# The last chunk of a gated delta rule step: pairs of joins issued in turn, and the first output projection ahead of the last inverse

## The edit

On TensorE in chunk 7, the projection `o0` moves from behind the output product to the front of the last inverse. The first eight `t64` move from in front of the output product to behind it, and are issued in turn with the second eight `x64`, one of each; the two work on different halves of the array and different banks. VectorE's add of `o0` moves to the front of the last gating. ScalarE does 6 exponentials instead of 10 before it moves the second `x64`, and 10 instead of 6 behind it.

```diff
--- before.py
+++ after.py
@@ -1571,6 +1571,11 @@
                             pe.matmul(out[64:96, to], t.X32[96:128, u, :], t.TTc[96:128, u, :], start=True, stop=True)
                             mm = pe.matmul(banks[5][0:32, to], t.X32[32:64, u, :], t.TTc[32:64, u, :], start=True, stop=True)
                         mm.then_inc(spare_ready, 1)
+                    if scan and c == 7:
+                        moved(pe, "yt0")
+                        moved(pe, "yt1")
+                        since(pe, wo_in, z["wo_in"] + (16 if load_wo else 0))
+                        project("o0", 0)
                     if scan:
                         inverse(c)
                         queries(c)
@@ -1579,13 +1584,6 @@
                     if conv and c in (2, 4, 6):
                         for i in (0, 1) if c == 2 else (2, 3):
                             piece(c // 2, i)
-                    if follow and c == 7:
-                        pe.wait_ge(back_in, z["back_in"] + 16 * NB32)
-                        moved(pe, "y32")
-                        pe.wait_ge(x_moved, z["x_moved"] + 2)
-                        for u in range(8):
-                            mm = t64(banks[5], u)
-                        mm.then_inc(joined, 1)
                     if past and c == 3:
                         turn_y("pyt1", 1, 1)
                     if scan:
@@ -1644,16 +1642,16 @@
                         pe.wait_ge(y_normed, z["y_normed"] + first + 1)
                         for i in range(2):
                             turn_y(f"yt{i}", 0, i)
-                    if scan and c == 7:
-                        moved(pe, "yt0")
-                        moved(pe, "yt1")
-                        since(pe, wo_in, z["wo_in"] + (16 if load_wo else 0))
-                        project("o0", 0)
                     if follow and c == 7:
                         if scan:
                             pe.wait_ge(news_moved, z["news_moved"] + NC)
+                        pe.wait_ge(back_in, z["back_in"] + 16 * NB32)
+                        moved(pe, "y32")
+                        pe.wait_ge(x_moved, z["x_moved"] + 2)
                         for u in range(8):
+                            tm = t64(banks[5], u)
                             mm = x64(banks[3], 8 + u)
+                        tm.then_inc(joined, 1)
                         mm.then_inc(joined, 1)
                     if scan and c == 7:
                         project("o1", 1)
@@ -1839,13 +1837,13 @@
                     if conv and c == 7:
                         act.wait_ge(ngc_ready, z["ngc_ready"] + 1)
                         act.wait_ge(masked, z["masked"] + 1)
-                        exps(0, U // 2).then_inc(G_ready, 1)
-                        act.wait_ge(masked, z["masked"] + 2)
-                        exps(U // 2, U // 2 + 2)
+                        exps(0, U // 2 - 2)
                     if follow and c == 7:
                         move_x64(1, banks[3])
                     if conv and c == 7:
-                        exps(U // 2 + 2, U).then_inc(G_ready, 1)
+                        exps(U // 2 - 2, U // 2).then_inc(G_ready, 1)
+                        act.wait_ge(masked, z["masked"] + 2)
+                        exps(U // 2, U).then_inc(G_ready, 1)
 
         @block.vector
         def _(dve):
@@ -1991,6 +1989,8 @@
                         dve.transpose(t.TTc[:, :, :], t.Tc[:, :, 0:S32]).then_inc(turned, 1)
                     if conv and c == 5:
                         tap(2, 3)
+                    if scan and c == 7:
+                        add("o0", 0, b * L)
                     if scan and c < NC - 1:
                         next_state(c)
                     if scan:
@@ -2018,8 +2018,6 @@
                         guess(t.roots[:, :], t.sums[:, :]).then_inc(guessed, 1)
                     if follow and c == 7:
                         move_t64(0, banks[5])
-                    if scan and c == 7:
-                        add("o0", 0, b * L)
                     if conv and c == 7:
                         tap(3, 3)
```

## What the kernel has to compute

```python
# per head, per chunk j: solve a unit lower triangular system, then scan over chunks
attn = -(kb_j @ k_j.T * decay), strictly lower           # (chunk x chunk)
T    = inverse of (I - attn), row by row
v_corr, k_cd = T @ vb_j, T @ (kb_j * exp(g_j))
for j in chunks:                                         # state st: 128 x 128
    v_new = v_corr - k_cd @ st
    out_j = exp(g) * (q_j @ st) + (q_j @ k_j.T * decay, lower) @ v_new
    st    = st * exp(g_last) + (k_j * exp(g_last - g)).T @ v_new
y = rmsnorm(out * silu(z)) @ W_out                       # summed over the heads
```

## The kernel as it stood

| what | value |
|---|---|
| median of 3 runs | 2802.44 us |
| profiled execution, its own time | 2799.3 us |
| span of the profile | 2797.6 us |
| TensorE busy, all | 2553.6 us (91%) |
| VectorE busy | 1810.9 us (65%) |
| GpSimd busy | 1636.9 us (59%) |
| ScalarE busy | 1513.1 us (54%) |
| output projection (line 1475), 520 matmuls | 244.4 us |
| second joins `t64` (line 1635), 1024 records | 218 ns median each |

### One profiled run, no edit

How to read it: one execution, slowest core, us unless ns; L and a number is a source line. 1 busy time by engine, 2 the same in 40 slices (tenths; PEclk the granted TensorE clock), 3 DMA queues, 4 the chain that set the end, 5 groups by cost and what they waited for, 6 DMA issues and landing times. The chain is left out here.

```text
span 2797.6 us, 50301 instructions
## 1 busy us (share of the span) xinstructions
PE 2553.6 (91%) x18018; PEld 1770.0 (63%) x18018; DVE 1810.9 (65%) x3628; ACT 1513.1 (54%) x3303; POOL 1636.9 (59%) x3447
## 2 busy tenths in 40 slices
PE   6898866799999999999999999999999999997797
PEld 3454643577777777777776777777777777765343
DVE  5674544677777777777677777777777776763233
ACT  4451424466666666666565666666666655652222
POOL 0681433666667666666666666676666666663101
PEclk9998978899999999999999999999999999999899
DMA  1000001111121111111111112111111111110000
GB/s 63 1 1 31 1 15 42 50 43 54 42 70 50 54 58 42 50 43 50 43 50 43 54 39 61 55 54 63 45 50 43 50 43 50 43 54 5 31 8 23
DMA packets 99158, 116.22 MB, mean 42 GB/s; under 512 B 74592, under 2 KB 77536, under 8 KB 90464
## 3 DMA queue, kind: packets, MB, share of 16 engines
q1 hardware_dynamic: 98336, 112.75, 13.0%
q10 hardware_dynamic: 576, 0.26, 0.0%
HBM read 101.20 MB, written 2.88 MB: 37 GB/s over the span
## 5 line engine op out<-in xcount | busy, mean ns | idle before, releaser
L1435 PE MATMUL psum<-x,d_w 128*128 128x512 f32 x1024 | 495.9, 609 | 27.2 <-DVE d_cv L1866 12.5
L1388 POOL TENSOR_TENSOR d_inv<-d_inv,d_prod 128x126 f32<-128x126 f32 (+22 forms) x992 | 364.5, 367 | 77.7
L1384 POOL TENSOR_TENSOR d_prod<-d_inv,d_blk 128x126 f32<-128x126 f32 (+22 forms) x992 | 349.5, 352 | 77.6 <-DVE d_blk L1955 2.3
L1435 PEld LDWEIGHTS psum<-x,d_w 128*128 128x128 f32 x1024 | 188.9, 195 | 173.8 <-issue 136.7
L1697 ACT ACTIVATE d_Und<-psum,d_sc 128x128 f32<-128x128 f32 x448 | 139.7, 364 | 281.3 <-PE psum L1485 281.3
L1901 DVE SCALAR_TENSOR_TENSOR d_rest<-psum,d_mine,d_V 128x128 f32<-128x128 f32 x448 | 136.1, 346 | 206.8 <-PE psum L1544 206.6
L1444 PE MATMUL psum<-d_wz,x 128*128 128x256 f32 x1024 | 268.1, 384 | 0.1
L1866 DVE SCALAR_TENSOR_TENSOR d_cv<-psum,d_taps,d_cv 128x1023 f32<-128x1023 f32 (+2 forms) x192 | 243.6, 1269 | 19.7 <-ACT d_cv L1728 18.4
L1475 PE MATMUL psum<-d_yq,d_wo 128*128 128x512 f32 x520 | 244.4, 603 | 0.8 <-ACT d_yq L1683 0.8
L1913 DVE SCALAR_TENSOR_TENSOR d_S<-d_S,d_mine,psum 128x128 f32<-128x128 f32 x384 | 115.9, 344 | 189.7 <-PE psum L1499 189.7
L1689 ACT ACTIVATE d_z<-psum 128x256 f32<-128x256 f32 x256 | 97.7, 381 | 201.5 <-PE psum L1444 199.9
(11 more groups left out here) (288 smaller groups left out, 5956.2 us busy)
## 6 DMA issues: line engine op xcount, KB each, us to landing
d_G<-rows SPq DMA_DIRECT2D x32, 1024.0 KB, 5.2
d_qe<-rows SPq DMA_DIRECT2D x32, 1024.0 KB, 4.7
d_w<-in_w_heads SPq DMA_DIRECT2D x17, 512.0 KB, 3.7
d_inv<-seed SPq DMA_DIRECT2D x32, 256.0 KB, 2.6
d_TT<-d_TTc SPq DMA_DIRECT2D x128, 64.0 KB, 2.3
d_wz<-in_w_gates SPq DMA_DIRECT2D x16, 256.0 KB, 3.3
d_wo<-in_w_out SPq DMA_DIRECT2D x16, 256.0 KB, 2.6
x<-in_x SPq DMA_DIRECT2D x2, 1024.0 KB, 6.1
```

What stands on the lines that cost most here:

```text
L1384: pool.tensor_tensor(prod, T[:, 0:m, j:j + 1].to_broadcast([P, m, w]), mid(A[:, j, j + 1:], m), ALU.mult).then_inc(solve_step, 1)
L1388: pool.tensor_tensor(T[:, 0:m, j + 1:], T[:, 0:m, j + 1:], prod, ALU.add).then_inc(solve_step, 1)
L1435: mm = pe.matmul(wide[:, j * W:(j + 1) * W], t.w[:, kt, w * P:(w + 1) * P], x[:, kt, b * L + j * W:b * L + (j + 1) * W], start=kt == 0, st ...
```

## Timing with the edit

The kernel needs nearly the same time, 0.23% more.

The change made the kernel slower by about a quarter of a per cent: 2809.02 us (median of 8 runs, 2803.64 to 2810.79) against 2802.28 us for the kernel before beside it. The ratio is 1.0023 with a 95% interval of 1.0014 to 1.0032.

The account below looks back on a forecast made before the run. TensorE was taken to bound the steps, busy 79 of 82 us. The state product starting some 0.2 us later in thirty full steps gives 6 to 7 us more: 2808 us, range 2786 to 2821 us.

Parts of the forecast that it names:

- First: TensorE, chunk 7: o0 needs ScalarE's yT moves and holds TensorE about 1.7 us, so the last inverse starts about 1.55 us later.
- Second: ScalarE from the last inverse on: almost no gap, waits of 0.22 and 0.27 us disappear, first scaled news about 1.05 us later.
- Third: First state product of the next step: slack of 0.85 to 0.9 us is below the delay, start some 0.2 us later.
- Fourth: VectorE and GpSimd: their earlier start on the next matrices is not what TensorE waits for; no size given.
- The strongest way to the other side: ScalarE's delay is 0.6 us instead of 1.05, slack covers it, each step gains about 0.25 us, time about 2795 us.
- a stretch of 82 us for one step: TensorE's load: it was taken as busy for 79 of a step's 82 us.
- the joins in turn save about 1.1 us: TensorE at the step's end: if the eight x64 and eight t64 overlap, about 1.1 us of joins is saved.

## Afterwards

### Why the prediction was right

The forecast was 2808 us, slower by a little; 2809.02 us was measured, 0.23% slower than before. The chances given were 0.39 for slower by over 0.2% and 0.34 for within 0.2%; with an interval of 0.14 to 0.32%, the runs show the direction but do not tell these two apart. The forecast rested on four steps.

First, that `o0` would hold back the last inverse. It needs ScalarE's two moves of yT, so it cannot fill the whole idle time ahead of the inverse, and it then holds TensorE, for about 1.7 us by the forecast and 1.79 us by the timeline; 1.55 us of delay were forecast and 1.59 us measured (the inverse starts 2.98 instead of 1.39 us after the step's last keys product).

Second, that ScalarE's chain from that inverse to the next step's first scaled news (the new values that the first state product adds to the state) has almost no slack. It had two waits, 0.22 and 0.27 us; both vanished, and the news came 0.99 us later, where 1.05 us were forecast.

Third, that this delay is larger than the 0.9 us by which the news had been ready too early. TensorE waits 1.01 us for them, and the first state product starts 0.14 us later than before. The forecast said 0.2 us; the rest came from a place that it did not see: the output product now follows the state product after 0.53 us instead of 0.43, since the state product's weights are loaded only when the wait ends. Together that makes the step 0.23 us longer (65.42 instead of 65.19), 7.0 us in 30 steps, and the medians differ by 6.7 us. That the number came out so close is partly luck: the foreseen delay alone would have given about 4 us.

Fourth, that VectorE and GpSimd starting earlier brings nothing. GpSimd's packing of the next matrices starts 1.0 us earlier after the last keys product (15.43 instead of 16.46 us), and from the state product to the next last keys product TensorE takes 50.42 us where it took 50.33; the 0.10 us above explain that.

The main cause of the slower time is therefore the projection `o0` ahead of the last inverse, and it is shown, not only argued: with that move alone the kernel was slower by 0.12% (interval 0.03 to 0.21%) and its step was 65.43 us, as with the whole change (65.42, against 65.19 before). With the joins in turn alone (the small `t64` and `x64` products issued alternately) it was faster by 1.1%, 2775.37 us against 2806.24 on the same chip. And with the whole change, but one silu of 0.95 us moved out of ScalarE's chain to behind the scaled news, the step fell to 64.47 us and the kernel took 2778.65 us on that chip. The strongest way to the other side was that ScalarE's news would come only 0.6 us later instead of 1.05. It was 0.99, so that did not happen.

Two things were off. The prediction took a stretch of 82 us for one step; a step is 65.2 us, as the distance of the last keys products shows. TensorE's share is 97% in either (63.16 of 65.18 us from one last keys product to the next), and the sum does not depend on it. And the prediction reckoned that the joins in turn save about 1.1 us, but did not say what they would be worth without the other half of the change. They are the larger effect: with them alone the state product started 0.93 us earlier, and the projection's move hides that completely.

The Trainium skill, page "TensorEngine Tiling (Array Packing)", section "Key Properties", says that different tiles can execute weight loads and matmuls in parallel. The trace agrees: 16 products on two different quarters of the array took 1.08 us in turn, and 8 on one quarter took 1.07 us.

### What to carry to other kernels

Before work is moved into an idle slot of the busiest engine, ask what the instruction behind that slot releases. Here a projection of 1.8 us went into a slot of 0.8 us ahead of an inverse that starts an 11 us chain on ScalarE, and TensorE paid at the chain's other end, in the next step. A bundle of two changes can hide a gain of 1%. The halves do not add up: the projection's move alone cost 0.12%, the joins alone gained 1.1%, and both together lost 0.23%, because at the point where the two engines meet again the later one sets the time. So time the bundle with each half left out, and look at the slack at that point.

### What the runs showed of the hardware that was not expected

A state product whose weights begin to load only when the product starts cost about 0.10 us more than one whose weights were loaded ahead. The load of line 1499, first in the kernel before, then in the kernel after:

```profile
1443.11 0.19 PEld L1499 LDWEIGHTS psum<-d_Und,d_K 128*128 128x128 f32 x1 [0.24 <-issue]
...
1448.87 0.30 PEld L1499 LDWEIGHTS psum<-d_Und,d_K 128*128 128x128 f32 x2 [1.83 <-ACT d_Und L1695]
```

Before the change the first load stands 0.43 us ahead of the product (1443.54) and the next product follows after 0.43 us; after it, load and product start together when the wait ends, and the next product follows after 0.53 us. It is no matter of this seam alone: of 223 state products at full clock in the trace of the kernel before, the 120 with the load ahead are followed after 0.43 us, the other 103 after 0.54 us (medians). At the seam the same 0.10 us show with `o0` moved alone and with the joins in turn alone, and not in the kernel before with the news ahead of the silu, where the load is ahead too.
